# Layer norms of a four-layer graph network's tail: from whole groups on ScalarE to single PSUM banks shared with VectorE

### What is the reference?

```python
def _layernorm(x, axis=-1, eps=1e-05):
    m = jnp.mean(x, axis=axis, keepdims=True)
    v = jnp.var(x, axis=axis, keepdims=True)
    return (x - m) / jnp.sqrt(v + eps)
...
# _L2_gnn_ref: a convolution in the basis U of eigenvectors of the graph's normalised Laplacian
agg = jnp.einsum('bmn,bmd->bnd', U, features)
h = jax.nn.relu(jnp.einsum('bnd,hd->bnh', agg, W0) + b0)
out = jnp.einsum('bnh,oh->bno', h, W1) + b1
ret = jnp.einsum('bnm,bmo->bno', U, out)
...
# _L3_gnn_ref
aggregated = jnp.einsum('bnm,bmd->bnd', adj, x)
h = (1.0 + eps) * x + aggregated
h = jax.nn.relu(h @ W1 + b1)
return h @ W2 + b2
...
x = _layernorm(x + _L0_gnn_ref(x, adj, ...), axis=-1)
x = _layernorm(x + _L1_gnn_ref(x, adj, ...), axis=-1)
x = _layernorm(x + _L2_gnn_ref(x, adj, ...), axis=-1)
x = _layernorm(x + _L3_gnn_ref(x, adj, ...), axis=-1)
```

### Which lines change?

Both layer norms go through the four banks one by one, and are shared between two engines. For bank `b`, VectorE sums the channels out of PSUM (`mean`: one reduction of 128 x 512 to 128 x 4, one product that makes the negative mean). ScalarE takes four squares with a sum, and the square root of the bank's four columns (`deviations`). VectorE takes the reciprocal, and writes the normalised values with four `tensor_scalar` instructions out of PSUM (`normalise`), each with two operands of one value per partition. On VectorE the sums of bank `b` stand ahead of the normalised values of bank `b - 1`. The copies with a sum, and the normalising instructions on ScalarE, are gone.

The next group's transposes no longer wait for `out_ready`. The products `u` of bank `b` wait for it instead, since they write the PSUM bank that the layer norm reads. `o_out` moves from the buffer of `o_ut` to that of `o_h0`, and ScalarE's wait for the stores moves from the first transposes' move to the first hidden layer.

```diff
-        o_h3, o_out, o_scrap = o_agg, o_ut, o_u
+        o_h3, o_out, o_scrap = o_agg, o_h0, o_u
...
         def v_tail(v, st, lp):
+            def mean(ps, nth, b):
+                at = slice(4 * b, 4 * b + 4)
+                v.wait_ge(S(ps), nth)
+                lp(v.tensor_reduce(f_ln[:, 0, at], PB(4 + b), X, ALU.add))
+                v.tensor_scalar(f_ln[:, 1, at], f_ln[:, 0, at], -1.0 / D, None, ALU.mult).then_inc(S("scale_ready"), 1)
+            def normalise(dst, ready, nth, b):
+                v.wait_ge(S("deviation"), nth)
+                lp(v.reciprocal(f_ln[:, 3, 4 * b:4 * b + 4], f_ln[:, 2, 4 * b:4 * b + 4]))
+                for g in range(4 * b, 4 * b + 4):
+                    ins = v.tensor_scalar(dst[:, g, :], pg(4 + b, g % 4), f_ln[:, 1, g:g + 1], f_ln[:, 3, g:g + 1], ALU.add, ALU.mult)
+                ins.then_inc(S(ready), 1)
             for q in range(GROUPS):
-                for n in range(2):
-                    v_scale(v, lp, 3 * GROUPS + 2 * q + n + 1)
+                for n, (ps, dst, ready) in enumerate((("ret_ps", o_x3, "x3_ready"), ("gin_ps", o_out, "out_ready"))):
+                    nth = 3 * GROUPS + 8 * q + 4 * n
+                    mean(ps, 4 * q + 1, 0)
+                    for b in range(1, 4):
+                        mean(ps, 4 * q + b + 1, b)
+                        normalise(dst, ready, nth + b, b - 1)
+                    normalise(dst, ready, nth + 4, 3)
...
+            def deviations(q, n):
+                for b in each:
+                    nth = 8 * q + 4 * n + b + 1
+                    a.wait_ge(S("scale_ready"), 3 * GROUPS + nth)
+                    for g in range(4 * b, 4 * b + 4):
+                        ins = a.activation(o_scrap[:, g, :], pg(4 + b, g % 4), ACT.Square, bias=f_ln[:, 1, g:g + 1], accum_out=f_ln[:, 2, g:g + 1])
+                    ins.then_inc(S("stats"), 1)
+                    a.wait_ge(S("stats"), 9 * GROUPS + nth)
+                    at = f_ln[:, 2, 4 * b:4 * b + 4]
+                    a.activation(at, at, ACT.Sqrt, bias=eps_ln, scale=1.0 / D).then_inc(S("deviation"), 1)
...
-                a.wait_ge(S("ret_ps"), 4 * q + 4)
-                a_stats(a, lambda g: pg(4 + g // 4, g % 4), o_scrap, done + 6 * q)
-                a_normalise(a, o_x3, lambda g: pg(4 + g // 4, g % 4), nth + 1, "x3_ready")
+                deviations(q, 0)
...
-                a.wait_ge(S("gin_ps"), 4 * q + 4)
-                a_stats(a, lambda g: pg(4 + g // 4, g % 4), o_scrap, done + 6 * q + 3)
-                a_normalise(a, o_out, lambda g: pg(4 + g // 4, g % 4), nth + 2, "out_ready")
+                deviations(q, 1)
...
-                else:
-                    t.wait_ge(S("out_ready"), 4 * q)
                 for b in each:
                     transposes(t, b, lambda g: vt[:, 16 * q + 4 * b + g, :], S("ut_ps"))
...
                 for b in each:
                     t.wait_ge(S("ut_ready"), count(b))
+                    if q:
+                        t.wait_ge(S("out_ready"), 4 * q + b - 3)
                     for g in of:
                         ins = t.matmul(pg(4 + b, g), turn[:, 4 * b + g, :], o_ut[:, 4 * b + g, :], start=True, stop=True)
```

More of the change, by code:

```diff
@@ L1660, in v_tail @@
         def v_tail(v, st, lp):
-            for q in range(GROUPS):
-                for n in range(2):
-                    v_scale(v, lp, 3 * GROUPS + 2 * q + n + 1)
+            def mean(ps, nth, b):
[9 more added lines that the diff above has]
+                ins.then_inc(S(ready), 1)
+            for q in range(GROUPS):
+                for n, (ps, dst, ready) in enumerate((("ret_ps", o_x3, "x3_ready"), ("gin_ps", o_out, "out_ready"))):
[5 more added lines that the diff above has]
+                    normalise(dst, ready, nth + 4, 3)
         def a_tail(a):
             each = range(4)
-            done = 9 * GROUPS
+            def deviations(q, n):
[8 more added lines that the diff above has]
+                    a.activation(at, at, ACT.Sqrt, bias=eps_ln, scale=1.0 / D).then_inc(S("deviation"), 1)
             def moved(dst, b, bank, ps, ready, count):
@@ L1681, in a_tail @@
                 count = lambda b: 4 * q + b + 1
-                nth = 3 * GROUPS + 2 * q
-                if q:
-                    a.wait_ge(S("out_stored"), 64 * q)
                 for b in each:
@@ L1690, in a_tail @@
                     moved(o_agg, b, b, "agg_ps", "agg_ready", count(b))
+                if q:
+                    a.wait_ge(S("out_stored"), 64 * q)
                 for b in each:
```

### What did one profiled run look like?

The page is one execution under the profiler, slowest core; times in us unless marked ns, Lnnn a source line. Parts: engine busy times, 40 slices in busy tenths (PEclk is TensorE's granted clock), DMA queues, the critical chain, the costliest instruction groups (busy, mean ns, idle before and its releaser), DMA issues.

```text
span 6618.7 us, 60317 instructions
## 1 busy us (share of the span) xinstructions
PE 2494.6 (38%) x16082; PEld 1631.6 (25%) x16082; DVE 5105.1 (77%) x19726; ACT 1400.2 (21%) x4744; POOL 417.4 (6%) x89
## 2 busy tenths in 40 slices
PE   1544444444372644719061163010583000100576
PEld 0121122222241323315051153010473000100454
DVE  4666666666799999999869977999798999999300
ACT  0000000001223324142220021133231121122255
POOL 0000000000000000000112031010330100100000
PEclk9666665555576675858585586555796555555788
DMA  5000000000000000000120003100002000200110
GB/s 114 13 16 26 15 15 17 18 19 23 25 13 7 7 7 8 13 7 0 20 53 0 0 7 72 25 0 0 7 14 97 0 0 1 87 0 0 38 51 13
DMA packets 142053, 140.46 MB, mean 21 GB/s; under 512 B 28445, under 2 KB 128426, under 8 KB 134826
## 3 DMA queue, kind: packets, MB, share of 16 engines
q1 hardware_dynamic: 141738, 136.97, 7.6%
HBM read 110.43 MB, written 26.41 MB: 21 GB/s over the span
## 4 chain that ended last, share of the span: by engine, by line
DVE 66%; PE 19%; DMA 5%; issue 5%; ACT 3%; SPq 1%; DVEq 0%; POOL 0%; ACTq 0%; PEldq 0%
PE psum L1829 7%; DVE big_b L1028 4%; DVE gvec L363 2%; DVE big_b L1032 2%; DMA big_b<-rows_dram 2%; PE psum L1849 1%; DVE big_b L1026 1%; DVE big_b L647 1%; DVE big_b L650 1%; DVE big_a L1038 1%; DVE vt L487 1%; DVE big_a L1036 1%; DVE big_b L1031 1%; DVE big_a L361 1%; DVE big_b L1082 1%
## 5 line engine op out<-in xcount | busy, mean ns | idle before, releaser
L1829 PE MATMUL psum<-big_a 128*32 128x508 f32 (+59 forms) x4032 | 445.6, 613 | 39.4 <-ACT big_a L1792 39.4
L1990 PE MATMUL psum<-plane,big_b 128*128 128x128 f32 x192 | 36.9, 373 | 871.5 <-DVEq L1163 854.8
L1282 DVE RECIPROCAL f_ln<-f_ln 128x16 f32<-128x16 f32 x20 | 5.1, 253 | 430.6 <-ACT f_ln L1391 429.1
L1482 PE MATMUL psum<-plane,big_a 128*128 128x128 f32 x192 | 50.1, 429 | 650.5 <-ACT big_a L1398 627.8
L1980 PE MATMUL psum<-big_b 128*128 128x128 f32 x384 | 64.0, 344 | 606.3 <-ACT big_b L1913 606.3
L1990 PEld LDWEIGHTS psum<-plane,big_b 128*128 128x128 f32 x192 | 33.0, 197 | 873.7 <-issue 855.5
L1976 PE MATMUL psum<-vt,big_b 128*128 128x128 f32 (+1 forms) x384 | 70.3, 368 | 469.5 <-POOLq L1193 469.5
L1533 PE MATMUL psum<-big_b 128*128 128x512 f32 x544 | 243.7, 610 | 0.0
L1028 DVE RECIPROCAL big_b<-big_b 128x512 f32<-128x512 f32 x70 | 234.7, 3353 | 2.4
L356 DVE TENSOR_TENSOR dot_parts<-psum,plane 128x8 f32<-128x8 f32 (+6 forms) x109 | 20.8, 191 | 274.3 <-PE psum L1829 274.3
L1652 POOL TENSOR_TENSOR big_a<-big_a,plane 128x2048 f32<-128x2048 f32 x28 | 185.5, 6625 | 731.7 <-ACT big_a L1616 601.9
(11 more groups left out here) (682 smaller groups left out, 10416.5 us busy)
## 6 DMA issues: line engine op xcount, KB each, us to landing
big_a<-rows_dram SPq DMA_DIRECT2D x4, 4096.0 KB, 12.2
vt<-pairs_dram SPq DMA_DIRECT2D x504, 32.0 KB
big_a<-rows_dram SPq DMA_DIRECT2D x4, 2048.0 KB, 17.2
big_a<-rows_dram SPq DMA_DIRECT2D x2, 3072.0 KB, 19.8
big_b<-rows_dram SPq DMA_DIRECT2D x2, 3072.0 KB, 26.7
big_b<-adj SPq DMA_DIRECT2D x2, 2048.0 KB, 17.6
big_b<-adjT SPq DMA_DIRECT2D x2, 2048.0 KB, 39.3
lap_dram<-big_b SPq DMA_DIRECT2D x4, 1024.0 KB, 11.2
```

The source lines that it names most:

```text
L1482: ins = t.transpose(psum[0:parts, bank, g * N:(g + 1) * N], src(g), ident)
L1829: ins = t.matmul(psum[i * SPAN:i * SPAN + MW, 0, 0:4 * wide], v_masked[:, i, q * MW:(q + 1) * MW], anode[:, g:g + 4, k + 1:N + 2 * u], sta ...
```

### How fast was the old version?

| what | before |
|---|---|
| median of 3 runs | 6610.08 us (6607.97 to 6614.09) |
| the profiled execution's own time | 6620.51 us |
| its span in the trace, first to last instruction | 6618.7 us |
| stretch that holds the tail | 6196 to 6619 us of the span |
| busy in these 423 us: PE, ACT, DVE | 291, 225, 3.4 us |
| PE's idle time in the tail that ends with ScalarE's normalised values | 50.8 us (4 times, before line 1760), 50.7 us (3 times, before line 1482) |

### Did it help?

Run time went down by 1.8%.

The changed kernel took 6492.78 us (median of 4 runs, 6488.17 to 6493.44) against 6611.31 us before (4 runs): ratio 0.9819, 95% interval 0.9802 to 0.9836, 118.5 us less. Forecast were 122.8 us less. The profiled execution took 6488.17 us, its span is 6486.4 us.

A forecast was written before the change was run, and what follows sets the result against it. TensorE's tail waits for ScalarE's layer norms, whole stretches of 170 us, were taken as the bound. Gains of 59.4 + 50.8 + 12.6 = 122.8 us took runs from 6610.1 to 6487 us; range 6475 to 6508.

The forecast's parts named there:

- layer norm 1: From the end of `ret` to the first hidden product: four stretches of 7.4 in place of 89.0 us, 59.4 us less.
- layer norm 2 into `agg`: Between groups, forecast up to `u`: three transitions of 3.5 us in place of 61.3 us together, 50.8 us less.
- the end: Last layer norm to the end of the span: 7.0 in place of 19.6 us, 12.6 us less.
- VectorE's normalising instruction: 128 columns out of PSUM on VectorE: 0.28 us without per-partition operands, 0.35 with one, 0.41 with two.
- The overlap of 0.08: VectorE instructions that don't wait for each other overlap, each some 0.08 us below the price of one.
- N: VectorE's second step for a bank: reciprocal, four normalising instructions and two handoffs, 1.41 us.
- M + N: VectorE's two steps for a bank, sum with four-column product (M, 0.94 us) and normalising (N, 1.41 us): 2.35 us.
- The rival by the Trainium skill's rule: VectorE's normalising instructions don't overlap: N = 1.65 us, layer norm 1 takes 8.12 us, 3 us less gain, 6490; chance 0.10.
- The rival that it falls all the same: TensorE's clock falls at `u` and `h3`, seven places: 10 to 21 us lost, 6497 to 6508 us; chance 0.12.
- The exchange between engines: Rival: bank-wise passing between VectorE and ScalarE costs more than the group; at x = 10, 6727 us, slower; chance 0.02.

The follow-up runs named there:

- VectorE in turn: Changed kernel, but VectorE normalises bank b directly behind the sums of bank b, not behind those of bank b + 1: tail 341.3 us, ratio 0.9875.
- the kernel that kept TensorE busy: Kernel before, with 52 useless products ahead of TensorE's wait for layer norm 1 and 70 ahead of layer norm 2's between groups: tail 413.1 us, ratio 0.9987.
- banks on ScalarE alone: Changed kernel with sum, squares, root and normalised values on ScalarE, bank by bank; VectorE keeps reciprocal and product: tail 371.8 us, ratio 0.9920.
- sharing without the overlap with the products in front: Changed kernel, but VectorE's sum of every bank waits until all four banks of products are there: tail 358.4 us, ratio 0.9911.
- the last version: Changed kernel with ScalarE's first two moves of the next group's transposes ahead of layer norm 2's last four squares: tail 299.2 us, ratio 0.9806.

### Why was the prediction right?

The mechanism was the one forecast, stretch by stretch. Measured are the sums over the groups of the starts in the table above:

| step | forecast gain | measured gain |
|---|---|---|
| layer norm 1, four times | 59.4 us (7.40 left) | 88.5 - 30.7 = 57.8 us |
| layer norm 2 into `agg`, three times | 50.8 us (into `u`) | 71.7 - 21.1 = 50.6 us |
| the end | 12.6 us | 19.6 - 7.2 = 12.4 us |
| sum | 122.8 us | 120.8 us; tail 121.5 us, runs 118.5 us |

The 0.7 us between 120.8 and 121.5 lie ahead of the end of the first `ret` (52.9 us before, 52.2 after).

**Where the sum was off.** The stages' gains fall 2.0 us short. 0.5 of it is the kernel before: I took 89.0 us for its four layer norms 1, and from the end of `ret` they were 88.5. 1.1 us lies in layer norm 1 now: the first hidden product starts 7.7 us behind `ret`, not 7.4, in each of four groups. The term that was mis-sized is VectorE's normalising instruction. It has two per-partition operands, and I took the price with one, 0.35 us; it costs 0.40, near the 0.41 that I had as the upper bound. The overlap of 0.08 was right. N = 1.41 us takes 1.16 us for four of them, which no row or run shows: four take 1.37. That the sum still came out so near is in part luck, since a second error cancels most of the first. A bank on VectorE took 2.28 us, less than my M + N = 2.35, because instructions overlap where I had put handoffs: the sum of a bank starts 0.09 us before the last normalising instruction ends, and the reciprocal 0.09 us before the product ends. So the last two banks' normalised values ended at 3.73 and 5.73 us behind `ret`, not at 3.69 and 5.58. The remaining 0.1 us is `h3`'s own: behind a stall a bank of it took 1.89 us to the start of the next stage (6242.90 to 6244.79), not 1.78. The sum out of PSUM (0.69), the squares (1.51), the root (0.30) and the handoffs between engines (0.02 to 0.03) came out as priced.

**The rule on the pipe.** The rival by the Trainium skill's rule (VectorE: DVE Perf Modes, "The DRAIN you can't avoid") gave 6490 us, nearer to the measured 6493 than my 6487, but for another reason. Instructions without a wait do overlap here, by 0.08 us, and waits between them cost 0.13 us each. Price by price the trace goes against the rule as the prediction had it; the time can't decide between 3 us. The same section adds that a next instruction that is not held, as it calls it, starts earlier, which the prediction left out; the overlap of 0.08 us agrees with that.

**The clock.** The rival that it falls all the same is out for the changed kernel: 1.00 in the 267 us that matter, over `u` and `h3` both. It was closer than I thought. 1.63 us of waiting left `u` at full clock, 2.80 us did not (VectorE in turn). Once clocks are counted, the change is worth more than its waits: some 9 of its 121.5 us are products at full clock, by the kernel that kept TensorE busy.

**The exchange between engines** is mostly hidden: VectorE is busy for 74 us, and ScalarE waits for it 51.9 us. In the time it shows as some 0.7 us in each layer norm 1 (forecast: 0.3), as the 1.63 us ahead of each `u` (forecast: 1.7), and in the last layer norm, behind which no product is left.

**The halves.** Each with the early transposes, banks on ScalarE alone bring 51.2 us, sharing without the overlap with the products in front 64.6, and both 121.5; the early transposes alone bring 3.1 and on top of both 14. So neither half is enough, but each is worth about half: they nearly add up, and the kernels with one half also lose to the clock in `u` what the changed kernel doesn't. In the second of them the engines still hand over bank by bank, and `h3` starts behind the first bank (4.5 us behind `ret`). Two engines that share a layer norm of all four banks at once were not run, so how much of the 64.6 us is the sharing alone stays open. What remains between groups is ScalarE's move behind its last squares, of which the last version took 1.0 us in each transition away.

### What carries over to other kernels?

When a reduction stands between two matmul stages, cut it by the units in which the stage in front delivers, and then compare the time of a unit on the slowest engine with the delivery: 5.08 us a bank on one engine against 1.75 us delivered left most of the wait, 2.3 us shared between two left next to none. On the engine that has both the first and the last step of a unit, put the last step behind the next unit's first one. Moving a stage ahead of a wait gains little as long as the wait behind it ends as late as before.

### What was not expected?

Work ahead of the tail that no edit touched ended up to 20 us apart between executions (6175.7 to 6195.7 us). Effects of 2 to 15 us were told from the tail's trace, one execution of each kernel, not from run times; and the tail's own first part, up to the end of the first `ret`, still varied by 1.9 us.

Transposes at full clock changed next to nothing between groups, because ScalarE's first move waited for a store's landing (2.47 us); and starting `u` 2.9 us earlier gave two thirds back through the clock. In the first case a second wait, not named by the longest row, held what the first one seemed to hold; in the other the wait had only moved, and the clock took most of what was left.
